# The band of weights read back as two transfers of 64 rows, stores of the result on GpSimd's queue, other urgencies

### What is the reference?

```python
x = x + attn(layernorm(x))
x = x + ffn(layernorm(x))

# attn, 16 heads, 64 positions back, 16 features of disp and 64 of val per head
disp = (x @ W_disp).reshape(B, T, nh, bd).transpose(0, 2, 1, 3)
val = (x @ W_val).reshape(B, T, nh, hs).transpose(0, 2, 1, 3)
strain = disp_win - disp[:, :, :, None, :]              # each token against the 64 up to it
bond_act = gelu(strain @ W_strain + rel_emb @ W_pos)
bond_logits = (bond_act @ W_bond)[..., 0]
damage = sigmoid((gelu(strain @ W_dmg + b_dmg) @ W_dmg_out)[..., 0] + b_dmg_out[0])
weights = softmax(where(cmask, bond_logits - 10.0 * damage, -inf))
out = einsum('bntd,bntde->bnte', weights, val_win)
return out.transpose(0, 2, 1, 3).reshape(B, T, C) @ W_cproj

# ffn
xr = mu_r * x + (1.0 - mu_r) * x_prev
xk = mu_k * x + (1.0 - mu_k) * x_prev
return sigmoid(xr @ W_r.T) * (square(relu(xk @ W_k.T)) @ W_v.T)
```

### What does the change do?

The read of a tile's band, until now one transfer of 128 rows with a source of three dimensions, is issued as two transfers, one for each half of the partitions. The stores of the result go from SyncE's queue to GpSimd's program, behind the last addition of their tile. The table of ranks has other numbers, two assumed landings are longer (dump 5.0 for 4.2, read 4.5 for 4.0), and copies out of PSUM change their engine: lnev of the halo and yev of tiles 12 and 13 go from VectorE to ScalarE.

```diff
-SIDE = {"lnev": (-1, 13), "yev": (0, 14), "bev": (0, 14), "valev": (-1, 10), "appev": (8, 2)}
+SIDE = {"lnev": (0, 13), "yev": (-1, 12), "bev": (0, 14), "valev": (-1, 10), "appev": (8, 2)}
...
 URGENT = {name: u for u, names in {
-    6: "val sexp",
-    8: "smax cp weight",
-    10: "snorm app",
-    11: "valev",
-    12: "trl lnev dsd dsdev str fin",
-    15: "ln2s",
-    18: "ln mix",
-    20: "lns ssum btr bev",
+    2: "str smax",
+    4: "lns snorm ln2s",
+    6: "valev dsd sexp",
+    8: "lnev cp weight",
+    10: "val app",
+    12: "trl dsdev fin",
+    15: "ln2",
+    18: "ln bev mix",
+    20: "ssum btr",
     25: "disp dispev appev yev k kev ffn",
     30: "rth",
-    35: "ln2 ytr r",
+    35: "ytr r",
     40: "x2 kv",
 }.items() for name in names.split()}
-FRONT = 35
-LAST = 5
+FRONT = 20
+LAST = -5
...
-LANDING = {"ldx": 5.0, "vst": 4.0, "dump": 4.2, "read": 4.0, "ldv": 5.5, "ldx1": 3.0, "ldx2": 5.7, "out": 4.0}
+LANDING = {"ldx": 5.0, "vst": 4.0, "dump": 5.0, "read": 4.5, "ldv": 5.5, "ldx1": 3.0, "ldx2": 5.7, "out": 4.0}
...
-                    add(("out", 2 * s + i // 2), "sp", 0.1, (("fin", s, i),), (), (f"x2{place(2 * s + i // 2)}",))
+                    add(("out", 2 * s + i // 2), "pool", 1.0, (("fin", s, i),), (), (f"x2{place(2 * s + i // 2)}",))
...
+            elif st[0] == "out":
+                t = st[1]
+                e.wait_ge(g_fin, 2 * (t + 1))
+                e.dma_start(out=d_out[128 * t:128 * t + 128, :], in_=s_x2[place(t)][:, :]).then_inc(l_out[place(t)], 16)
...
                 if t >= 2:
-                    e.wait_ge(l_read, 16 * (t - 1))
+                    e.wait_ge(l_read, 32 * (t - 1))
...
-                e.dma_start(out=s_e[:, :], in_=AP(d_eb.tensor, 63 + (t % 2) * EB_SLOT,
-                                                  [[64 * (EB_P - 1) + 64, 2], [EB_P - 1, 64], [1, EB_P]])).then_inc(l_read, 16)
-            elif nm == "out":
-                e.wait_ge(g_fin, 2 * (t + 1))
-                e.dma_start(out=d_out[128 * t:128 * t + 128, :], in_=s_x2[place(t)][:, :]).then_inc(l_out[place(t)], 16)
+                for a in range(2):
+                    e.dma_start(out=s_e[64 * a:64 * a + 64, :],
+                                in_=AP(d_eb.tensor, 63 + (t % 2) * EB_SLOT + a * (64 * (EB_P - 1) + 64),
+                                       [[EB_P - 1, 64], [1, EB_P]])).then_inc(l_read, 16)
...
             elif nm == "btr":
-                e.wait_ge(l_read, 16 * (t + 1))
+                e.wait_ge(l_read, 32 * (t + 1))
```

### Where does the old version spend its time?

One profiled execution on the slowest core, in us unless ns is written; L12 is line 12 of the kernel. 1 busy time (PEld: TensorE's weight loads), 2 busy tenths in 40 slices (PEclk: granted clock), 3 DMA queues, 4 the chain that ended last, 5 costly groups with the idle time before them and its releaser, 6 DMA issues.

```text
span 831.7 us, 13184 instructions; the slowest of 8 cores (823.6 to 831.7 us)
## 1 busy us (share of the span) xinstructions
PE 526.7 (63%) x4443; PEld 278.6 (34%) x4443; DVE 633.3 (76%) x754; ACT 651.4 (78%) x648; POOL 172.5 (21%) x125
## 2 busy tenths in 40 slices
PE   3476624598366752558777556848576737873797
PEld 2233301243043221225343233425333423533453
DVE  5798898599899973579999966799959946971261
ACT  1799999689999993779999967889979967732232
POOL 3145012011200431010401503113121502211022
PEclk9699756787669795669987978959879968996799
DMA  8789934301000454200100533403201420233001
GB/s 226 135 154 180 188 77 131 99 14 39 1 1 0 101 145 98 88 25 2 34 18 7 174 101 100 127 27 103 90 11 52 99 70 11 77 85 104 15 26 76
DMA packets 57539, 64.76 MB, mean 78 GB/s; under 512 B 35827, under 2 KB 37251, under 8 KB 57476
## 3 DMA queue, kind: packets, MB, share of 16 engines
q1 hardware_dynamic: 50756, 52.84, 22.0%
q0 software_dynamic: 5904, 10.75, 8.8%
q10 hardware_dynamic: 816, 0.34, 0.2%
HBM read 56.72 MB, written 17.96 MB: 90 GB/s over the span
## 4 chain that ended last, share of the span: by engine, by line
DMA 31%; DVE 24%; PE 16%; issue 13%; ACT 9%; POOL 4%; SPq 1%; DVEq 1%; POOLq 0%; ACTq 0%
DMA s_e<-Ebuf 17%; DMA Ebuf<-s_w 10%; DVE s_ring L827 9%; ACT s_ring L1068 6%; DMA s_xt<-xs 4%; PE ps_q L1282 3%; PE ps_q L1301 2%; DVE s_mx L854 2%; DVE s_bst L765 2%; DVE s_xk L933 2%; PE ps_x L1231 2%; ACT s_ring L1063 2%; POOL s_w L651 2%; PE ps_q L1271 2%; PE ps_q L1326 2%
## 5 line engine op out<-in xcount | busy, mean ns | idle before, releaser
L827 DVE TENSOR_TENSOR s_ring<-s_D 128x4096 bf16<-128x4096 bf16 (+2 forms) x128 | 294.3, 2303 | 27.2 <-PE ps_x L1231 24.4
L1068 ACT ACTIVATE s_ring<-s_ring,s_pcols 128x512 bf16<-128x512 bf16 (+1 forms) x378 | 291.2, 856 | 5.8 <-DVE s_ring L827 5.7
L1063 ACT ACTIVATE s_ring<-s_ring,s_bdmgc 128x4096 bf16<-128x4096 bf16 x64 | 231.7, 3651 | 17.1 <-DVE s_ring L827 17.0
L1231 PE MATMUL ps_x<-s_ring,s_bd 128*32 128x256 bf16 (+1 forms) x1512 | 96.4, 365 | 115.8 <-ACT s_ring L1063 51.0
L657 POOL TENSOR_TENSOR s_rs<-s_ve,s_mhalf 128x1 f32<-128x1 f32 (+2 forms) x34 | 58.7, 1727 | 437.4 <-DVE s_ve L770 437.2
L1271 PE MATMUL ps_q<-s_ident,s_e 128*128 128x128 bf16 x256 | 28.0, 286 | 118.5 <-DMA s_e<-Ebuf 118.5
L1231 PEld LDWEIGHTS ps_x<-s_ring,s_bd 128*32 128x32 bf16 x1512 | 34.0, 102 | 163.7 <-issue 162.0
L1301 PE MATMUL ps_q<-s_xk,s_wk 128*128 128x256 bf16 x512 | 68.9, 298 | 5.5 <-DVE s_xk L933 5.4
L645 POOL TENSOR_TENSOR s_x<-s_th,s_x 128x512 f32<-128x512 f32 x24 | 50.9, 2130 | 80.2 <-DVE s_th L951 80.2
L1282 PE MATMUL ps_q<-s_wcp,s_stageS 128*128 128x512 bf16 x256 | 64.9, 410 | 0.0
L1313 PE MATMUL ps_q<-s_wr,s_xr 128*128 128x512 bf16 x256 | 64.6, 401 | 0.5 <-DVE s_comb L856 0.5
(11 more groups left out here) (123 smaller groups left out, 705.4 us busy)
## 6 DMA issues: line engine op xcount, KB each, us to landing
s_v<-VALbuf SPq DMA_DIRECT2D x16, 512.0 KB, 6.2
s_e<-Ebuf SPq DMA_DIRECT2D x16, 512.0 KB
s_x<-xs SPq DMA_DIRECT2D x15, 512.0 KB, 7.5
s_xt<-xs SPq DMA_DIRECT2D x13, 512.0 KB, 5.7
out<-s_x SPq DMA_DIRECT2D x12, 512.0 KB, 3.4
VALbuf<-s_stageS SPq DMA_DIRECT2D x16, 256.0 KB, 6.4
Ebuf<-s_w SPq DMA_DIRECT2D x16, 256.0 KB, 5.4
s_wval<-W_val POOLq DMA_DIRECT2D x8, 256.0 KB, 13.0
```

Source lines behind the costliest of these rows:

```text
L827: e.tensor_tensor(AP(s_ring[:, :].tensor, ring(G), [[NR * 4096, 128], [2 * w, n], [w, 2], [1, w]]), AP(d, 2 * pi * DW + 1 + offset(G, 0), ...
L1063: e.activation(out=at, in_=at, func=AF.Gelu, bias=s_bdmgc[:, 0:1]).then_inc(a_act, 1)
L1068: k = e.activation(out=at, in_=at, func=AF.Gelu, bias=s_pcols[:, j:j + 1])
L1231: i = e.matmul(logits(G)[32 * cg:32 * cg + 32, w * ht:w * ht + w], s_bd32[:, pi * 128 + v * 32:pi * 128 + v * 32 + 32], act, start=(v == 0 ...
```

### What were the times without the change?

| | before |
|---|---|
| time, median of 3 runs | 834.51 us (832.45 to 844.24) |
| profiled execution: time, span of the slowest core | 833.35 us, 831.7 us |
| ScalarE (ACT) busy | 651.4 us, 78% |
| VectorE (DVE) busy | 633.3 us, 76% |
| TensorE (PE) busy | 526.7 us, 63% |
| GpSimd (POOL) busy | 172.5 us, 21% |
| chain that ended last: DMA s_e<-Ebuf (reads), DMA Ebuf<-s_w (dumps) | 17%, 10% of the span |
| TensorE's longest wait by releaser: btr (L1271) for s_e<-Ebuf | 118.5 us, 15 times, longest 13.8 us |

### What was expected?

Bound by the weights' trip through DRAM (dump, band read, transposes), one tile after another with one s_e. Tail 18, reads 30, dumps 10, order and queue 6: together 64 us off 834.5, giving 770 us, 742 to 797.

### What happened to the run time?

The kernel now needs 10.6% less time.

| | before | after |
|---|---|---|
| time, median | 834.31 us (832.45 to 844.24) | 747.30 us (746.02 to 750.91) |
| ratio, 95% interval | | 0.8942 (0.8866 to 0.9019) |
| span of the profiled core | 831.7 us | 746.2 us |
| ScalarE (ACT) busy | 651.4 us, 78% | 652.1 us, 87% |
| VectorE (DVE) busy | 633.3 us, 76% | 636.8 us, 85% |

The two engines with the most work do as much as before, in 87 us less. From the page of the changed kernel: first two lines of the chain that ended last (by engine, then by line), then DMA issues (what is written and read, engine, count, KB each, median us from issue to landing).

The account below looks back on a forecast made before the run.

Parts of the forecast that it names:

- The reason for the slow read: Read of the band into s_e: few DMA engines carry it, share 0.13, 2 of 16, source with outer dimension 2.
- The read was taken as 6 us after the change: Last chunk's read, 13.14 us before: two transfers of 64 rows should spread like the load of s_v, 6.2 us.
- Dumps that had stood behind a read: Dumps issued behind a read wait for it, 13.63 and 16.53 us; should fall towards their undisturbed 5 us.
- The tail: Last chunk, nothing else left to do: dump and read of 16.5 + 13.1 become about 5 + 6, 18 us off.
- What lies ahead of the last softmax: Outside the tail: some 30 us from fifteen reads, 10 from dumps behind them, 6 from the order of the work.
- fifteen reads: Reads outside the tail: some 30 us back; over nine, ScalarE is busy 93.98 of 120 us, 26 us idle.
- the order and the freed queue: Reads landing near the order's assumed time and stores no longer holding up SyncE's queue: some 6 us more.
- The strongest way to the other side: Shared queue, landing after 13 us; new order starves strain loop; GpSimd issues delay reciprocal roots: 845 us; slower 0.02.

### Why was the prediction right, and which term was too small?

**Main cause: the read of the band from DRAM ran on 2 of 16 DMA engines, and as two transfers of 64 rows it runs on all.** With that edit alone the kernel fell from 832.4 to 748.9 us; with everything but that edit it took 834.5 us. The whole change took 747.3 us. The forecast was 770 us (742 to 797): the mechanism was right, the gain of 64 us too small against the 87 us measured.

*The reason for the slow read* had been taken from a DMA share of 0.13 while a read ran, and from the outer dimension of 2 in its source: the rows lie 2047 elements apart, but between rows 63 and 64 it is 2111, so the source is written as 2 times 64 rows. That was right. It is the shape and not the number of transfers: two transfers that keep the break between rows 63 and 64, cut by columns, took 12.4 to 15.8 us where they stood on the chain that ended last, at a DMA share of 0.13 again, and the kernel 835.7 us. Two transfers without the break land in 4.9 us each. The Trainium skill, page "DMA: Bandwidth & Descriptors", section "Why a DMA increments its semaphore by 16 and not by 1", says that the number of engines is the largest one up to 16 that divides the slowest dimension of both sides; for 2 on one side and 128 on the other that is 2, for 64 rows it is 16. The traces agree, by the share of 0.13 and by 480 small packets more in the changed kernel, which is 16 reads x (2 x 16 - 2). The Trainium skill, same page, section "Rules for kernel authors", calls two transfers to disjoint halves of the partitions not worth it, since both use all 16 engines anyway. Here it was worth 83.5 us, because the one transfer did not use them; the halves are merely a way to be rid of the break.

*The read was taken as 6 us after the change.* Both halves together, from the first issue to the last landing, take 4.5 to 9.7 us, in the median 5.6 us. *Dumps that had stood behind a read were to fall to 5 us.* Before, the seven dumps issued while a read was under way took 9.8 to 16.5 us and the other nine 3.7 to 5.5 us. After, the six that are issued during a read take 3.7 to 7.2 us, and the last one, of 16.53 us before, takes 4.2 us. With the read alone changed no dump takes more than 7.6 us. So the long wait of a dump was the read's, too.

*The tail was to give 18 us* (the last dump and read at 5 + 6 us instead of 16.5 + 13.1). From the last softmax to the transposes of the last tile it took 39.8 us before and 21.0 us after: 18.8 us. The size is nearly hit, in part by luck: the two transfers became 21 us shorter (4.2 and 4.5 us), and mainly the FFN of the pair before, not the transfers, now fills this stretch.

*What lies ahead of the last softmax was to give 46 us* (30 for fifteen reads, 10 for dumps, 6 for the order and the freed queue). *This is the term that was too small: it measured 64.6 us.* The prediction had counted ScalarE's idle time inside stretches in which a read runs. ScalarE's idle time up to the last softmax, taken apart by what is under way (us; a read up to about its landing, a dump only where no read runs):

| | before | after | forecast gain | measured gain |
|---|---|---|---|---|
| ahead of the first dump | 22.8 | 23.7 | none | -0.9 |
| a read under way | 38.2 | 1.4 | 30 | 36.8 |
| only a dump under way | 9.9 | 1.9 | 10 | 8.0 |
| neither | 36.3 | 13.7 | 6, from the order | 22.6 |
| together | 107.1 | 40.6 | 46 | 66.5 |

The second and third line are the difference of window and busy time in the sum lines over these windows, reads and dumps before, then reads and dumps after (ScalarE only):

```profile
sum 203.50, ACT 165.31; mean ACT 11.81
```

```profile
sum 37.05, ACT 27.19; mean ACT 2.47
```

```profile
sum 87.21, ACT 85.82; mean ACT 6.13
```

```profile
sum 45.39, ACT 43.49; mean ACT 3.11
```

The dumps came out nearly as forecast. The reads were scaled too low: 26 us in nine of them are 43 us for fifteen in proportion, not 30, and the fourteen ahead of the last softmax held 38.2 us. The largest miss is the last line but one: the count stopped at the landing, and 22.6 us were gained where neither a read nor a dump was under way. The forecast had only 6 us beside reads and dumps, and those for the order.

The likely reason is the order of the work, which is fixed ahead of time. The copies of the band and of the weighted values, which come after the read, stand at set places in the order of ScalarE and VectorE, with the strain loop's work for the next chunk behind them; while such a copy waits, that work can't start. The waits ahead of the last softmax fit: ScalarE waited 39.0 us for the weighted values and 17.0 us for VectorE's subtractions before, 2.3 and 5.4 us after; VectorE waited 23.0 us for the transposed band before and 0.5 us after. So busy time inside the window of a read did not make the read harmless: part of the delay was paid after it. These 22.6 us come with the read and not with the new order: in the kernel with the read alone changed ScalarE is idle for 44.5 us up to the last softmax, 13.2 us of it where neither is under way, as little as with the whole change. Which of the copies costs how much was not isolated by a run.

*The order and the freed queue, 6 us,* gave nothing that was measured: ratio 1.0025 (1.0001 to 1.0049) without the new read, and with the stores put back on SyncE's queue the time was 746.9 us. SyncE then stands 283 us before stores again, but what it holds up was not needed sooner.

*The strongest way to the other side* had been that two transfers on one queue would land after 13 us all the same. With the break kept in both it did come so, to 835.7 us; without the break it didn't. That the new order would starve the strain loop, or GpSimd's issues hold up the reciprocal roots, did not come: the whole change takes 747.3 us, with the old order 748.9 us, with the stores back on SyncE 746.9 us.

*What bounds it now:* ScalarE is busy 87% of the span and VectorE 85%, and the strain loop's gelus and subtractions lead the chain (gelus 12% and 5% by line, subtractions 11%), where transfers took 31%.

### What carries over to other kernels?

If a transfer takes two or three times as long as another of the same size, look at the DMA share of a window in which it runs alone: 0.13 was 2 engines of 16 here. Then look at the outermost dimension of both sides as the program is built, and cut the transfer where its steps break; a cut elsewhere, by columns, changed nothing here. When a late transfer feeds engines that keep a fixed order, the idle time while it is under way (38 us on ScalarE here) is not the whole gain: also count the idle time behind its landing, up to where the steps that it feeds have caught up (here 22.6 us more were gained where neither a read nor a dump was under way).

### What did the runs show of the hardware that was not expected?

The old read moved 512 KB on 2 engines in 13.0 to 15.6 us where it stood on the chain, and held up what came behind it on the same queue: a dump of 256 KB took 16.53 us behind a read and 4.57 us just before it. An outer dimension of 2 that continues the next one without a break is joined with it when the program is built and costs nothing: a read cut so landed in 4.4 us per half, and the kernel took 748.2 us in its one run.
